# Second attention on one core: late returns added and scaled at other places of a round, fillers for TensorE, two reorderings around the norms

## The edit

In DVE's round the addition of what the FFN returned for batch b+5 moves from ahead of the third group of maxima to behind the fourth, and its norm statistics to behind the rotation of k. The deviation (POOL), the scaling (ACT), the transposition (PE) and its copy (ACT) of that batch come one round later than before, and POOL takes the deviation ahead of its split. Round -1 gets seven filler matmuls, round 0 two, rounds 7 and 8 five. In round 7 DVE places the tokens of a batch before it applies the next norm, a wait of PE in the last rounds goes, and ACT copies the first normed batch of the second FFN ahead of an exponential.

```diff
--- before.py
+++ after.py
@@ -798,6 +798,10 @@
             def returned(c):
 
                 ffn_add(0, c)
+                returned_stats(c)
+
+            def returned_stats(c):
+
                 dve.wait_ge(ffn[0]["x"], 2 * c + 2)
                 waits(dve, norm[2]["rstd"], c - 1)
                 norm_stats(2, c, c % 2)
@@ -828,13 +832,12 @@
                 if n: b_max(b + 1, 1)
                 if isinstance(b, int) and b == 7:
                     norm_stats(3, 5, 1)
+                b_router(b, 1, (7,), router_second)
                 if isinstance(b, int) and b == 7:
                     norm_apply(3, 5, 1)
-                b_router(b, 1, (7,), router_second)
                 if isinstance(b, int) and b == 8:
                     norm_apply(3, 6, 0)
                 b_router(b, 2, (7,), router_first)
-                if b < 3: returned(b + 5)
                 if n: b_max(b + 1, 2)
                 if nnn: b_turn_q(b + 3)
                 if nn: b_repeat(b + 2, p)
@@ -842,12 +845,14 @@
                 b_router(b, 2, (7,), router_second)
                 b_router(b, 3, (7,), router_first)
                 if n: b_max(b + 1, 3)
+                if b < 3: ffn_add(0, b + 5)
                 if l:
                     dve.wait_ge(bs["y"], b)
                     xs = x[:, bass.ds((b - 1) * 2, 2), :]
                     dve.tensor_tensor(xs, xs, pb[0][:, 0:T].rearrange("p (u c) -> p u c", u=2), ALU.add
                                       ).then_inc(bs["x"], 1)
                 if nnn: b_turn_k(b + 3)
+                if b < 3: returned_stats(b + 5)
                 if isinstance(b, int) and b >= 7:
                     dve.wait_ge(bs["x"], b)
                     norm_stats(3, b - 1, (b - 1) % 2)
@@ -1050,10 +1055,9 @@
                 if l: b_outT(b - 1, 1 - p, 1)
                 if l and not c: b_attT(b - 1)
                 if nn: b_v(b + 2, p)
-                if 0 <= b < 4: norm_out(2, b + 4, p, S4[:, 3, :])
-                if router_at(b, 0) in (2, 7): b_router(b, 0)
+                if 1 <= b < 5: norm_out(2, b + 3, 1 - p, S4[:, 3, :])
+                if router_at(b, 0) in (1, 2, 7): b_router(b, 0)
                 if c: b_exp(b, 0)
-                if router_at(b, 0) == 1: b_router(b, 0)
                 b_router(b, 1)
                 if n: b_qT(b + 1, 1 - p, 1)
                 if c: b_exp(b, 1)
@@ -1063,7 +1067,7 @@
                 if nnn: b_latent(b + 3)
                 if c: b_outT(b, p, 0)
                 if c and l: b_attT(b - 1)
-                if b < 3: norm_scale(b + 5, 1 - p)
+                if 0 <= b < 4: norm_scale(b + 4, p)
                 if c: b_exp(b, 3)
                 b_router(b, 3)
 
@@ -1243,12 +1247,12 @@
                         inverse_deviation(3, c, c)
                 if there(b + 1):
                     b_place_v(b + 1, 1 - p)
+                if 0 <= b < 4:
+                    inverse_deviation(2, b + 4, p)
                 if there(b + 2):
                     b_split(b + 2, p)
                 if isinstance(b, int) and b in (5, 6):
                     inverse_deviation(3, b - 3, (b - 3) % 2)
-                if b < 3:
-                    inverse_deviation(2, b + 5, 1 - p)
                 if there(b + 1):
                     b_maxima(b + 1)
 
@@ -1309,6 +1313,11 @@
 
                 for _ in range(n):
                     pe.matmul(S4[:, k, 0:2 * P], ident, cst[:, 0:2 * P], start=True, stop=True)
+
+            def keep_busy_norms(n):
+
+                for _ in range(n):
+                    pe.matmul(pb[2][:, T:2 * T], ident, cst[:, 0:T], start=True, stop=True)
 
             pe.wait_ge(pool_const, 1)
             for _ in range(20):
@@ -1624,14 +1633,17 @@
                     for u in range(2):
                         last = pe.transpose(S4[:, 3, 0:P].bitcast(BF16)[:, u * P:(u + 1) * P], ms[:, u, :], identb[:, :])
                     last.then_inc(bs["mt"], 1)
+                if b == 7: keep_busy_norms(2)
                 b_router(b, 0, (7,), router_first)
                 if l:
                     b_values(b - 1, 1 - p, 3)
+                if b == 8: keep_busy(1, 3)
                 b_router(b, 0, (6,), router_first)
+                if b < 1: keep_busy(2, 2)
                 if n: b_tk(b + 1, 1 - p, 0)
-                if 0 <= b < 4:
+                if 1 <= b < 5:
                     pe.wait_ge(bs["mT"], b + 1)
-                    norm_transpose(2, b + 4, p, S4[:, 3, :])
+                    norm_transpose(2, b + 3, 1 - p, S4[:, 3, :])
                 if c: b_scoresT(b, p, 0)
                 if nn:
                     pe.wait_ge(bs["turnk"], b + 3)
@@ -1645,8 +1657,9 @@
                     pe.wait_ge(norm[3]["xnT"], router_at(b, 0))
                     waits(pe, ffn[1]["pos"], router_at(b, 0) - 1)
                 if n:
-                    if 0 <= b < 4:
-                        pe.wait_ge(norm[2]["xnT"], b + 5)
+                    if 1 <= b < 5:
+                        pe.wait_ge(norm[2]["xnT"], b + 4)
+                    if b < 0: keep_busy(1, 2)
                     b_scores(b + 1, 1 - p, 0)
                     if l: b_natural(b - 1, 1 - p)
                     b_tq(b + 1, 1 - p, 1)
@@ -1659,11 +1672,13 @@
                 b_router(b, 1, (7,), router_second)
                 if c: b_scoresT(b, p, 2)
                 b_router(b, 2, (7,), router_first)
+                if b < 0: keep_busy(2, 2)
                 if n: b_scores(b + 1, 1 - p, 2)
                 if nnn: b_q(b + 3, 1 - p)
                 if c: b_values(b, p, 1)
                 b_router(b, 2, (7,), router_second)
                 if n: b_scores(b + 1, 1 - p, 3)
+                if b == 8: keep_busy(2, 3)
                 if l:
                     pe.wait_ge(bs["att"], b)
                     if nnn:
@@ -1683,6 +1698,7 @@
                     for u in range(2):
                         last = pe.matmul(pb[0][:, u * D:(u + 1) * D], attT[:, u, :], wo[:, :], start=True, stop=True)
                     last.then_inc(bs["y"], 1)
+                if b < 0: keep_busy(4, 2)
                 if nnn:
                     pe.wait_ge(bs["max"], 12 * b + 23)
                     b_kv(b + 3)
@@ -1697,8 +1713,6 @@
 
                 if h in (1, 2):
                     pe.wait_ge(bs["max"], 12 * (h + 5))
-                if h in (1, 2, 3):
-                    pe.wait_ge(bs["mT"], h + 5)
                 if h == 2:
                     pe.wait_ge(pool_const, 7)
                 if there(h - 2):
```

## What the kernel has to compute

```python
x = x + attn_a(layernorm(x))        # 8 heads of 64, x is 8 x 256 x 128 f32
x = x + ffn(layernorm(x))           # one of 8 experts for each token, by argmax of its logits
x = x + attn_b(layernorm(x))        # 16 heads of 8, rotated q and k, mask by pages of 32
x = x + ffn(layernorm(x))           # the same weights

def ffn(x):                         # route, two matmuls of the chosen expert, times its probability
    probs = softmax(x @ w_gate + b_gate)
    h = relu(x @ W1[e] + b1[e])
    return (h @ W2[e] + b2[e]) * max(probs)

def attn_b(x):
    q = rope(x @ wq); lat = x @ w_down; k = rope(lat @ wk_up); v = lat @ wv_up
    s = where(page(k) <= page(q), q k / sqrt(8), min)
    return softmax(s) v @ wo
```

## Where the time went without the edit

| | |
|---|---|
| time, median of 3 runs | 468.68 us (467.40 to 468.87) |
| profiled execution, its own time | 468.14 us |
| its span | 466.2 us |
| mean granted TensorE clock | 0.91 |
| busy share of the span: PE, DVE, ACT, POOL | 87%, 65%, 50%, 46% |
| PE waited for DVE nm L767 in 212 to 352 us, at L1506 and at L1539 | 2.6 us and 1.2 us |
| PE L1513 waited for ACT QT L1021 in 212 to 352 us | 2.8 us |
| DVE busy in 262 to 272 us, 312 to 322 us | 9.45 us, 8.48 us |

### One profiled run, no edit

One profiled execution on the slowest core, in us unless ns is written; L12 is line 12 of the kernel. 1 busy time (PEld: TensorE's weight loads), 2 busy tenths in 40 slices (PEclk: granted clock), 3 DMA queues, 4 the chain that ended last, 5 costly groups with the idle time before them and its releaser, 6 DMA issues.

```text
span 466.2 us, 15366 instructions
## 1 busy us (share of the span) xinstructions
PE 405.4 (87%) x5230; PEld 317.2 (68%) x5231; DVE 301.8 (65%) x1081; ACT 232.5 (50%) x573; POOL 214.6 (46%) x335
## 2 busy tenths in 40 slices
PE   8999799998857799999679998999988889899980
PEld 8877578886645788986446665665655567699870
DVE  5777588888745445427858777778776555555443
ACT  1587556666411455524327765766555420355540
POOL 4443335666343144447754754654622444144440
PEclk9999999999755999999859998999898776899996
DMA  8999940000000121212000000000000000121216
GB/s 246 279 208 302 291 121 16 13 11 11 13 13 23 51 60 57 68 38 83 1 1 1 2 1 1 3 2 3 1 1 14 24 24 23 42 59 57 68 39 191
DMA packets 44614, 28.72 MB, mean 62 GB/s; under 512 B 7344, under 2 KB 40752, under 8 KB 44560
## 3 DMA queue, kind: packets, MB, share of 16 engines
q1 hardware_dynamic: 38368, 20.90, 16.3%
q0 software_dynamic: 2496, 5.13, 3.2%
q10 hardware_dynamic: 3696, 1.97, 1.4%
HBM read 12.83 MB, written 15.16 MB: 60 GB/s over the span
## 4 chain that ended last, share of the span: by engine, by line
PE 59%; DVE 17%; issue 8%; DMA 6%; ACT 4%; DVEq 2%; POOL 2%; SPq 1%; POOLq 0%; ACTq 0%
PE S L1471 7%; PE banks L1481 6%; PE S L1379 6%; PE banks L1338 5%; PE banks L1355 3%; PE banks L1513 3%; DVE nm L767 3%; PE banks L1596 3%; PE banks L1365 2%; PE S L1311 2%; PE S L1567 2%; DMA slots<-yo,token 2%; PE S L1566 2%; DMA xg<-rows 2%; PE banks L1290 2%
## 5 line engine op out<-in xcount | busy, mean ns | idle before, releaser
L937 ACT ACTIVATE E<-S,nmax 128x256 f32<-128x256 f32 x128 | 59.0, 477 | 40.9 <-DVE nmax L551 40.9
L1194 POOL DMA_INDIRECT slots<-yo,token x46 | 44.1, 958 | 72.5 <-DVE yo L707 71.8
L1032 ACT ACTIVATE E<-S 128x1536 f32<-128x1536 f32 x32 | 46.4, 1451 | 25.7 <-PE S L1572 25.7
L1153 POOL TENSOR_TENSOR vs<-Va,rden 128x512 f32<-128x512 f32 x32 | 33.3, 1040 | 49.2 <-DVE rden L586 47.8
L1471 PE MATMUL S<-xgT,W1s 128*128 128x128 f32 x368 | 51.4, 282 | 1.5 <-DVE xgT L693 1.3
L994 ACT ACTIVATE hT<-S,b 128x128 f32<-128x128 f32 x92 | 28.7, 363 | 40.8 <-PE S L1471 40.8
L1481 PE MATMUL banks<-W,hT 128*128 x368 | 48.8, 276 | 0.2
L767 DVE TENSOR_REDUCE nm<-banks 128x2 f32<-128x512 f32 x64 | 40.9, 680 | 12.2 <-PE banks L1539 12.2
L1471 PEld LDWEIGHTS S<-xgT,W1s 128*128 128x128 f32 x368 | 44.5, 191 | 4.7 <-issue 2.2
L1481 PEld LDWEIGHTS banks<-W,hT 128*128 128x128 f32 x368 | 44.8, 192 | 0.5 <-issue 0.5
L551 DVE TENSOR_REDUCE nmax<-S 128x4 f32<-128x1024 f32 x32 | 39.0, 1218 | 9.4 <-PE S L1379 9.0
(11 more groups left out here) (185 smaller groups left out, 947.9 us busy)
## 6 DMA issues: line engine op xcount, KB each, us to landing
rows<-zeros SPq DMA_DIRECT2D x1, 8768.0 KB, 34.4
xg<-rows SPq DMA_DIRECT2D x46, 64.5 KB
W<-in_L_ffn_W SPq DMA_DIRECT2D x1, 2048.0 KB, 10.3
x<-in_L_attn_a_x SPq DMA_DIRECT2D x4, 256.0 KB, 5.3
yg<-slots SPq DMA_DIRECT2D x8, 128.0 KB, 3.4
yg<-slots ACTq DMA_DIRECT2D x8, 128.0 KB, 3.7
slots<-yo,token POOLq DMA_INDIRECT x46
yg<-in_select SPq DMA_DIRECT2D x1, 512.0 KB, 7.7
```

Source lines behind the costliest of these rows:

```text
L937: last = act.activation(E[:, hp, h, c, :], S[hp % 2][:, h, c * T:(c + 1) * T], ACT.Exp, bias=nmax[:, hp, k:k + 1], accum_out=den[:, hp, k: ...
L1032: act.activation(Eb[:, q % 2, :, :], S4[:, 0:3, :], ACT.Exp, scale=SCALE_B).then_inc(bs["exp"], 1)
L1194: pool.indirect_dma_start(out=y_dram, out_offset=bass.IndirectOffsetOnAxis(token[:, turn_at, :], 0), in_=yo[:, turn_at % 2, :], in_offset=None
```

## A guess before measuring

The prediction took the second attention's rounds as bound by a chain between TensorE and VectorE. Its terms, 2.7 + 0.8 + 1.0 + 0.5 = 5.0 us, took 468.7 to 463.7 us, range 460.0 to 468.3 us.

## Timing with the edit

Change in run time: -2.7%.

The changed kernel took 456.23 us (median of 4 runs, 455.35 to 457.46), the kernel before 468.77 us (median of 4, 467.40 to 470.30). The ratio is 0.9726 with a 95% interval of 0.9679 to 0.9773: 12.5 us less, where 5.0 us were forecast. The profiled execution took 457.46 us, the slowest of the four; its span is 455.5 us, against 466.2 us.

The account below looks back on a forecast made before the run.

Parts of the forecast that it names:

- The last rounds and the routing: Round 7: the 5 us at clock 0.50 could return up to 2.5 us; counted 0.5 us with earlier places, wait removed.
- The copy ahead of the exponential in round 5: Round 5: a copy TensorE waits for moves ahead of a 1.45 us exponential; counted 0.8 us.
- The additions moved off the chain: Rounds 0 to 2: additions and statistics, 4.67 us, move behind the last maxima; about 2.7 us won.
- The fillers of the opening: Opening round: nine fillers in mostly idle time may hold the upper clock level; counted 1.0 us.
- The other side: Four rounds: moved work delays the keys' copy about 1.0 us each, fillers raise no clock; near 472.5 us, slower chance 0.09.

Follow-up runs that it names:

- returns alone: Kernel before with only additions, statistics, deviation, scaling and transposes at their new places, no fillers, old order around the routing: 468.08 us, ratio 0.9957.

## Afterwards

### Why it was faster than forecast

The forecast was 5.0 us, the result 12.5 us, 456.23 us and below the range of 460.0 to 468.3 us. The direction and the places of the terms were right; the sizes of three of the four were not. The stretches below lie between points that all traces have: VectorE's copy of the keys, once in each of the rounds -1 to 6, and GpSimd's last scatter of tokens behind the attention. The rounds -1 to 4, called the opening, shrank by 6.7 us where 3.7 us were forecast, and what follows up to the last scatter by 6.4 us where 1.3 us were forecast.

**The last rounds and the routing were put at 0.5 us; this step failed, and it is the main one.** The stretch from the copy of the keys in round 5 to the last scatter shrank from 72.1 to 65.7 us, in an execution that lost 1.5 us of it to a drop of the clock in round 6. Of the 6.4 us, 2.6 us lie in round 5, where the copy ahead of the exponential acts, and 3.8 us behind it. With all three reorderings undone and the fillers left out the stretch is 71.3 us, with the reorderings and no fillers 65.8 us; with the fillers and no reorderings it is 72.0 us. So the reorderings hold most of it. The largest is the order of the places and the norm on VectorE in round 7. With only that order undone, the kernel took 461.29 us, 5.1 us above the changed kernel, and the way from the first exponential of round 7 to the last scatter grew from 30.9 to 35.4 us. TensorE waited 1.2 us for the places, and its granted clock then fell to 0.50 where it had been 1.00. The same eight matmuls took 1.01 us and not 0.57. The kernel before waited 1.3 us at the same place. The forecast had seen the 5 us at 0.50 in that round and had written that up to 2.5 us could come back; it discounted them to 0.5 us because the clock of the tail moves. It should have asked what TensorE waited for ahead of the drop: that wait is a single step of the chain, and the change removes it. The order needs the fillers beside it: with the places first and no fillers, that way took 33.3 us, and the clock fell to 0.89 and lower, in one execution. TensorE's wait for the copied maxima adds little: undone together with the order it made the way from round 7 on 35.8 us in place of 35.4, and cost 0.6 us at the start of round 6.

**The copy ahead of the exponential in round 5 was put at 0.8 us.** Undone alone it cost 2.0 us in that round (19.1 against 17.1 us). The 0.8 us was counted as a wait; the granted clock of 0.83 behind the wait, where the changed kernel has 1.00, was not. The kernel with it undone took 459.65 us, 3.4 us above the changed kernel's median; the trace of one execution accounts for 2.0 of them, and the rest is open.

**The additions moved off the chain were put at 2.7 us of 4.67, and this was nearly right.** Alone they shortened the opening by 3.6 us (97.9 to 94.2 us). Rounds 0 and 1 gained 0.8 and 0.6 us, where the pairs of addition and statistics that left the chain had taken 1.0 and 1.6 us, and rounds 3 and 4 lost 0.2 us each. Round 2 gained 2.7 us, but about 1.5 us of that is luck: the profiled execution of the kernel before had a drop of the clock there, to 0.60, that an execution with the same instructions in that round did not have (18.4 against 16.9 us). That leaves about 2.1 us. The additions also got cheaper: 0.60 us a pair, where the one in round 2 had taken 1.60 us beside GpSimd.

**The fillers of the opening were put at 1.0 us.** All fillers alone shortened the opening by 3.8 us, of which 2.1 us in round 2, where none stands and where the same drop of the kernel before counts for about 1.5 us. The terms were also added as if each stood alone, and in round -1 they do not: fillers alone 0.9 us, returns alone 0, both 2.4 us. The fillers were taken to stand in time that is mostly idle. In round -1 of the changed kernel two pairs of them are on the chain of waits, with 0.92 us each, and the 2.4 us are what is left after paying for them. The kernel before granted 0.50 to 0.62 in that round, the changed one 1.00 throughout. By the Trainium skill (TensorE: Matmul & The Clock Gate, section "Part 1: The HAM clock gate (the 'warmup' mystery)"), "the default state is throttled, and activity releases the throttle". The trace of round -1 agrees in the direction: TensorE is busy for 8.59 of 10 us at 1.00 with both parts, and for 7.62 us at 0.58 with the returns alone.

**The other side, that the end of a round would be too crowded,** did not happen. VectorE still waited 1.04 us ahead of the copy of the keys that follows the first of the moved additions. Only rounds 3 and 4 grew, by 0.2 us each.

**Measured by themselves** the parts look smaller than they are. The fillers alone (0.9962 of the time before) and the returns alone (0.9957) each have an interval that reaches 1, and both together with the reorderings give 0.9726. The trace of single stretches told them apart where the times did not. What the second FFN does is not settled: it took 69.8 us in the profile before and 72.4 us in that after, with the same 53.0 us of TensorE work; one store of 3.96 us holds about 2 us of it.

### What to carry to other kernels

Where a stretch stands at half clock, look for the last wait of TensorE ahead of it, and price a change that removes this wait by the matmuls that would run at full clock behind it, and not by the wait alone: here 1.2 us of waiting cost 4.5 us, read from one execution of each kernel. On the engine that releases TensorE, put the result that TensorE waits for ahead of anything that itself waits for a third engine. Fillers and freed time on the pacing engine are to be tried together, since each may be worth nothing until the other is there.

### What the runs showed of the hardware

Two kernels with the same instructions and the same busy time up to a point (50 matmuls, 3.84 us busy in 5 us) were granted 0.66 and 1.00 in the next 5 us, a difference of 1.5 us that no instruction explains. A second such pair (1.37 us busy in 2.5 us) was granted 0.60 and 1.00, and its round took 18.4 and 16.9 us. One profile of such a kernel is good to about 1.5 us in a stretch.

Two additions on VectorE with two inputs in SBUF, of 128x128 f32 each, took 0.60 us together by themselves and 1.60 us beside GpSimd's TENSOR_TENSOR operations.
